# Expert blocks of 128 tokens, weights split ahead of use into DRAM, and an attention loop without a loop instruction

**Profiler page.** How to read it: one execution, slowest core, us unless ns; L and a number is a source line. 1 busy time by engine, 2 the same in 40 slices (tenths; PEclk the granted TensorE clock), 3 DMA queues, 4 the chain that set the end, 5 groups by cost and what they waited for, 6 DMA issues and landing times. The chain is left out here.

```text
span 809.9 us, 19110 instructions
## 1 busy us (share of the span) xinstructions
PE 710.5 (88%) x5631; PEld 633.6 (78%) x5631; DVE 605.9 (75%) x1217; ACT 533.9 (66%) x1062; POOL 479.4 (59%) x857
## 2 busy tenths in 40 slices
PE   3799999999869999999999435999979989899796
PEld 3799999999746767666666234999979989888795
DVE  3688788788658888888887484888758868777584
ACT  5777777777446767776675213887758777677582
POOL 3456656655544555555554356577667767676674
PEclk9899999999959999999999855999989999999899
DMA  8555555454000111111111065676646676666420
GB/s 252 187 170 170 172 169 181 159 180 131 2 1 28 37 48 40 40 40 40 41 45 41 33 214 165 208 225 225 213 149 207 233 233 213 228 208 230 137 72 1
DMA packets 62462, 108.71 MB, mean 134 GB/s; under 512 B 9521, under 2 KB 44592, under 8 KB 62416
## 3 DMA queue, kind: packets, MB, share of 16 engines
q1 hardware_dynamic: 54624, 94.55, 35.5%
q0 software_dynamic: 6976, 13.30, 5.2%
q10 hardware_dynamic: 816, 0.30, 0.1%
HBM read 98.92 MB, written 14.42 MB: 140 GB/s over the span
## 5 line engine op out<-in xcount | busy, mean ns | idle before, releaser
L136 DVE TENSOR_TENSOR w_lo<-w_in,w_hi 128x512 fp32r<-128x512 f32 x138 | 118.9, 864 | 0.0
L1145 ACT ACTIVATE hidden<-wide,b_cols 128x256 f32<-128x256 f32 x184 | 77.2, 470 | 50.5 <-PE wide L142 50.5
L140 PE MATMUL bank<-w_hi,hidden_hi 128*128 128x256 f32 x368 | 107.3, 291 | 0.0
L140 PE MATMUL wide<-slotT_hi,w_hi 128*128 128x256 f32 x368 | 105.1, 285 | 1.4 <-DVE slotT_lo L136 1.4
L141 PE MATMUL bank<-w_lo,hidden_hi 128*128 128x256 f32 x368 | 105.3, 286 | 0.0
L142 PE MATMUL bank<-w_hi,hidden_lo 128*128 128x256 f32 x368 | 105.2, 286 | 0.0
L141 PE MATMUL wide<-slotT_lo,w_hi 128*128 128x256 f32 x368 | 104.9, 285 | 0.0
L142 PE MATMUL wide<-slotT_hi,w_lo 128*128 128x256 f32 x368 | 104.7, 285 | 0.0
L385 ACT ACTIVATE dots_hi<-wide,inv_norm 128x384 fp32r<-128x384 f32 x96 | 55.8, 581 | 51.4 <-PE wide L142 47.7
L1048 POOL DMA_INDIRECT out<-finished,scatter_ids x46 | 57.8, 1257 | 47.3 <-POOL scatter_ids L1045 33.4
L814 DVE TENSOR_REDUCE neg_max<-wide 128x8 f32<-128x1024 f32 x64 | 78.1, 1222 | 9.5 <-PE wide L651 9.3
(11 more groups left out here) (202 smaller groups left out, 2154.9 us busy)
## 6 DMA issues: line engine op xcount, KB each, us to landing
w_in<-in_L_ffn_W SPq DMA_DIRECT2D x46, 1024.0 KB
xT_in<-in_xT SPq DMA_DIRECT2D x32, 512.0 KB, 3.4
xin<-in_x SPq DMA_DIRECT2D x32, 512.0 KB, 3.3
residual_rows<-row SPq DMA_DIRECT2D x32, 128.0 KB, 1.7
normed_rows<-row SPq DMA_DIRECT2D x32, 128.0 KB, 1.7
b_rows<-in_L_ffn_b SPq DMA_DIRECT2D x23, 128.0 KB
hb_all<-in_tok_wT SPq DMA_DIRECT2D x4, 256.0 KB, 6.5
qT<-max_T SPq DMA_DIRECT2D x64, 4.0 KB, 1.7
```

The costliest lines, as they stand in the source:

```text
L136: return nc.vector.tensor_tensor(dst, src, hi_part.bitcast(fp32), ALU.subtract)
L140: nc.tensor.matmul(acc, a_hi, b_hi, start=first, stop=False)
L1145: last = nc.scalar.activation(hidden[:, c, :], wide[:, p, (c % 2) * SLOT_TOKENS:(c % 2 + 1) * SLOT_TOKENS], ACT.Silu, bias=b1_cols[k][:, c ...
```

**Starting point.**

| | before |
|---|---|
| median of 3 runs | 814.52 us (814.29 to 816.93) |
| profiled execution, own time | 812.11 us |
| its span in the profile | 809.9 us |
| mean granted TensorE clock, share of 2.4 GHz | 0.943 |
| TensorE (PE) busy | 710.5 us (88%) |
| VectorE (DVE) busy | 605.9 us (75%) |
| ScalarE (ACT) busy | 533.9 us (66%) |
| GpSimd (POOL) busy | 479.4 us (59%) |
| read from and written to DRAM | 98.92 MB and 14.42 MB |

**Reference program.**

```python
def ref(x, ...):                                  # x: (32, 4, 128, 256) float32
    base, others = x[:, 0], x[:, 1:]
    dots = einsum('bsf,bntf->bnst', base, others)
    sim = dots / norm(base)[:, None, :, None] / norm(others)[:, :, None, :]
    aligned = einsum('bnst,bntf->bnsf', sim, others)
    h = concat([base, aligned]) @ W.T + b         # (32, 128, 256)
    h = h + attention(layernorm(h))               # 16 query heads of 16, one key and value head
    y = layernorm(h)
    gate = softmax(y @ Wg + bg); e = argmax(gate)
    o = silu(y @ W1[e] + b1[e]) @ W2[e] + b2[e]   # per token, its own expert
    return h + o * gate[e]
```

**Modification.** The 16 MB of expert weights are cut by the host into 64 units of 128 x 512. Each unit is loaded once, split by a copy on ScalarE and a subtraction on GpSimd, and both halves are stored to DRAM: 16 units during the token part (one every second image), 32 during the attention part (one an image), 16 during the first blocks of the expert part (three a block), each with four buffers. The expert part has 39 blocks of 128 tokens. A ring of three experts in SBUF holds split weights; an expert is loaded when the blocks of the one three before it are done. The tokens are now stationary and the weights move, 512 columns in the first product, at an address in the ring that a register gives. The hidden rows are transposed by TensorE ahead of the second product; b1 is added on VectorE. Normed and residual rows lie side by side in DRAM and come by one gather, six blocks ahead. The loops of the attention and the expert part are written out.

```diff
 def run_steps(eng, count, lag, step, unroll=2):
-    lead = -(-(lag + 2) // unroll) * unroll
-    for j in range(lead):
+    for j in range(count + lag):
         step(j // unroll, j % unroll)
-    with eng.Fori(lead // unroll, count // unroll) as i:
-        for u in range(unroll):
-            step(i, u)
-    for j in range(count // unroll * unroll, count + lag):
-        step(j // unroll, j % unroll)
...
+        def load_unit(eng, unit_in, n):
+            wait(eng, unit_lo_done, n - NU + 1)
+            eng.dma_start(unit_in[n % NU][:, :], w_units[n]).then_inc(unit_loaded[n % NU], 16)
+        def split_unit_high(act, unit_in, unit_hi, n):
+            act.wait_ge(unit_loaded[n % NU], 16 * (n // NU) + 16)
...
+            nc.scalar.copy(unit_hi[n % NU][:, :], unit_in[n % NU][:, :]).then_inc(unit_hi_done, 1)
+        def split_unit_low(gp, unit_in, unit_hi, unit_lo, n):
+            gp.wait_ge(unit_hi_done, n + 1)
+            gp.tensor_tensor(unit_lo[n % NU][:, :], unit_in[n % NU][:, :], unit_hi[n % NU][:, :].bitcast(fp32),
+                             ALU.subtract).then_inc(unit_lo_done, 1)
+        def store_unit(eng, unit_hi, unit_lo, n):
+            eng.wait_ge(unit_lo_done, n + 1)
+            for part, half in enumerate((unit_hi, unit_lo)):
+                eng.dma_start(w_split[part, n], half[n % NU][:, :].bitcast(fp32)).then_inc(unit_stored[n % NU], 16)
...
+                    if v := visit(i, u, 4, B, UNROLL2):            # attention part, sync engine
+                        store_unit(sp, unit_hi, unit_lo, FIRST + v[0])
+                    if v := visit(i, u, 0, B, UNROLL2):
+                        load_unit(sp, unit_in, FIRST + v[0])
...
+                    if v := visit(i, u, 2, B, UNROLL2):            # attention part, GpSimd
+                        split_unit_low(gp, unit_in, unit_hi, unit_lo, FIRST + v[0])
...
+                    if v := visit(i, u, 2, B, UNROLL2):            # attention part, ScalarE
+                        split_unit_high(act, unit_in, unit_hi, FIRST + v[0])
...
+                def load(e):                                       # expert part, sync engine
+                    for k in range(NU):
+                        sp.wait_ge(unit_stored[k], 32 * (E_UNITS // NU) * (e + 1))
+                    r, units = e % RING, slice(e * E_UNITS, (e + 1) * E_UNITS)
+                    for n in range(2):
+                        sp.dma_start(w_ring[:, r, n, :].rearrange("p (u c) -> p u c", c=UNIT).bitcast(fp32),
+                                     w_split[n, units].rearrange("u p c -> p u c")).then_inc(ring_loaded[r], 16)
...
+                for s in range(BLOCKS):                            # expert part, GpSimd
+                    for n in range(EARLY + PER_BLOCK * s, min(EARLY + PER_BLOCK * (s + 1), UNITS)):
+                        split_unit_low(gp, unit_in, unit_hi, unit_lo, n)
+                    gp.wait_ge(finished_ready, s + 2)
+                    gp.indirect_dma_start(out=out_rows, in_=finished[s % 2][:, :], in_offset=None,
...
+                    if s + LOOK < BLOCKS:
+                        gather(s + LOOK)
...
+                def up(s, ring):                                   # expert part, TensorE
+                    k = s % 2
+                    pe.wait_ge(slotT_lo_ready, s + 1)
+                    wait(pe, pre_ready, 2 * (s - 1))
+                    for half in range(2):
+                        for c in range(KC):
+                            cols = slice(c * HID + half * HALF, c * HID + (half + 1) * HALF)
+                            last = split_products(up_ps[k][:, half, :], slotT_hi[k][:, c, :], slotT_lo[k][:, c, :],
+                                                  w_ring[:, ring, 0, cols], w_ring[:, ring, 1, cols], c == 0, c == KC - 1)
+                        last.then_inc(up_ready, 1)
+                def hidden_transposes(s):
+                    pe.wait_ge(silu_done, s + 1)
+                    for half in range(2):
+                        wait(pe, hidden_lo_ready, 2 * (s - 1) + half + 1)
+                        for c in range(HC // 2):
+                            at = half * HALF + c * P
+                            last = nc.tensor.transpose(hiddenT_ps[half][:, c * P:(c + 1) * P], hidden[s % 2][:, at:at + P], ident[:, :])
+                        last.then_inc(hiddenT_ready, 1)
+                def down(s, ring):
+                    k = s % 2
+                    wait(pe, plus_b2_ready, s)
+                    for c in range(HC):
...
+                        cols = slice(W2_AT + c * E, W2_AT + (c + 1) * E)
+                        last = split_products(down_ps[:, 0:E], hidden_hi[k][:, c, :], hidden_lo[k][:, c, :],
+                                              w_ring[:, ring, 0, cols], w_ring[:, ring, 1, cols], c == 0, c == HC - 1)
+                    last.then_inc(down_ready, 1)
...
+                for s in range(BLOCKS + 2):
+                    if s < BLOCKS:
+                        need = pe.value_load(block_need[0:1, s:s + 1], min_val=1, max_val=NE)
+                        rings.append(pe.value_load(block_ring[0:1, s:s + 1], min_val=0, max_val=RING - 1))
+                        pe.wait_ge(experts_ready, need)
+                        up(s, rings[s])
+                    if 0 <= s - 1 < BLOCKS:
+                        hidden_transposes(s - 1)
+                    if s + 1 < BLOCKS:
+                        slot_transposes(s + 1)
+                    if 0 <= s - 2:
+                        down(s - 2, rings[s - 2])
```

More of the change, by code:

```diff
@@ L66, in tower @@
     TOKENS = B * P
[L67 to L71, removed]
+    BLOCKS = TOKENS // P + NE - 1
+    COLS = BLOCKS + BLOCKS % 2
+    FULL_BLOCKS = TOKENS // P
+    UNITS, _, UNIT = w_units.shape
+    E_UNITS = UNITS // NE
+    W_COLS = E_UNITS * UNIT
     TERMS = 6
@@ L170, in tower @@
         xnT_lo = [sb1(f"xnT_lo{k}", [P, KC, P], fp32r) for k in range(2)]
+        first_in = [sb1(f"first_in{k}", [P, UNIT]) for k in range(NU)]
+        first_hi = [sb1(f"first_hi{k}", [P, UNIT], fp32r) for k in range(NU)]
+        first_lo = [sb1(f"first_lo{k}", [P, UNIT], fp32r) for k in range(NU)]
         w_in = hb_all[:, B - NV * KC:B, :].rearrange("p (n c) e -> p n c e", n=NV)
@@ L207, in _ @@
                 load_x(1)
-                sp.dma_start(b1_in[:, :], b1.rearrange("e (c p) -> (e c) p", p=P)).then_inc(b1_loaded, 16)
-                for b in range(2, B + 2):
+                for b in range(2, B + 7):
                     if b < B:
@@ L212, in _ @@
                         load_xT(b)
+                    if b % 2 == 0 and b <= B:
+                        load_unit(sp, first_in, b // 2 - 1)
+                    if b % 2 == 1 and b >= 7:
+                        store_unit(sp, first_hi, first_lo, (b - 7) // 2)
+                for k in range(NU):
+                    sp.wait_ge(unit_stored[k], 32 * (FIRST // NU))
             @block.gpsimd
@@ L409, in _ @@
                         x_high(t + 2)
+                    if t < B and t % 2 == 1:
+                        split_unit_high(act, first_in, first_hi, t // 2)
                 nc.scalar.preload_act_table(ACT.Exp)
@@ L887, in tower @@
         front.close()
[L888 to L910, removed]
@@ L911, in tower @@
-        w1_hi_ready, w1_lo_ready = sem("w1_hi_ready"), sem("w1_lo_ready")
-        w2_hi_ready, w2_lo_ready = sem("w2_hi_ready"), sem("w2_lo_ready")
-        rows_cleared, gather_ids_ready, scatter_ids_ready = sem("rows_cleared"), sem("gather_ids_ready"), sem("scatter_ids_ready")
+        RING, LOOK = 3, 6
+        W2_AT = KC * HID
+        w_ring = sb("w_ring", [P, RING, 2, W_COLS], fp32r)
+        b1_ring = sb("b1_ring", [P, RING, HID])
+        b2_ring = sb("b2_ring", [P, RING, E])
+        rows_in = [sb(f"rows_in{j}", [P, 2 * E]) for j in range(LOOK)]
@@ new lines, in tower @@
+        slotT_hi, slotT_lo = pair("slotT_hi", [P, KC, P], fp32r), pair("slotT_lo", [P, KC, P], fp32r)
+        pre, hidden = pair("pre", [P, HID]), pair("hidden", [P, HID])
+        hidden_hi, hidden_lo = pair("hidden_hi", [P, HC, P], fp32r), pair("hidden_lo", [P, HC, P], fp32r)
+        plus_b2, finished = pair("plus_b2_", [P, E]), pair("finished", [P, E])
+        block_need = sb("block_need", [1, BLOCKS], i32)
+        block_ring = sb("block_ring", [1, BLOCKS], i32)
+        expert_end = sb("expert_end", [1, NE], i32)
@@ L914, in tower @@
+        ring_loaded = [sem(f"ring_loaded{r}") for r in range(RING)]
+        experts_ready = sem("experts_ready")
+        gathered = [sem(f"gathered{j}") for j in range(LOOK)]
+        scattered = [sem(f"scattered{k}") for k in range(2)]
+        rows_cleared = sem("rows_cleared")
         slotT_ready, slotT_hi_ready, slotT_lo_ready = sem("slotT_ready"), sem("slotT_hi_ready"), sem("slotT_lo_ready")
-        picks_ready, up_ready, down_ready = sem("picks_ready"), sem("up_ready"), sem("down_ready")
@@ L919, in tower @@
[L919 to L923, removed]
+        HALF = HID // 2
```

(142 more changed lines are left out.)

301 lines of the change are left out of this document (81 added, 220 removed).

**Forecast.** TensorE was taken to set the time where the change acts. From 814.5 us, 23 went for the experts, 3 for the first block and 3 for the attention part, and 1 was added for the token part: 786 us, range 762 to 812.

**After the run.** Change in run time: +2.9%.

The changed kernel is slower: 839.07 us (median of 4 runs, 837.3 to 841.02) against 814.81 us for the kernel before (4 runs), a ratio of 1.0294 with a 95% interval of 1.0271 to 1.0318.

What follows compares the result with a forecast made beforehand.

Steps and rivals of the forecast that it cites:

- The blocks of the expert part are bound by TensorE, and take 7.3 us instead of a share of 13.28 us for two: Expert part: 12 matmuls of 512 columns, 24 of 256 and 10 transposes take 2.9 + 2.9 + 1.5 = 7.3 us a block.
- 23 had been forecast: Expert part: the experts were put at 282 us, 23 us less than before.
- the 285 of the sum: Expert part: thirty-nine blocks take 285 us dense on TensorE, against 305 us before.
- Nothing else holds the blocks: Expert part: blocks priced by TensorE's dense time, 285 us, with only a remark that some waits will stay.
- Writing the attention loop out returns 3 us, after 768 KB of transfers a step have eaten part of 5: Attention part: at most 5 us back from writing out the loop, 3 us counted after unit copies and transfers.
- The loss named there in passing: Attention part: unit copies on ScalarE and GpSimd and 768 KB of transfers a step may eat part of 5 us.
- the limit of 5 us: Attention part: writing the loop out returns at most 0.21 us x 24 = 5 us.
- The step of 6.43 us: Attention part before the change: TensorE's step inside an iteration, set against 6.64 us on the mean of the loop.
- The first expert block starts 3 us sooner, since rows come with one gather and weights lie ready: Start of the expert part: first block some 3 us sooner, its rows by one gather and its weights ready.
- The gather six blocks ahead removes the wait for rows: Expert part: gathering six blocks ahead, with no copied index, should remove the wait for rows, 17.5 us before.
- The token part loses 0 to 2 us: Token part: stays TensorE-bound and loses 0 to 2 us to the added transfers.
- The strongest way to slower: Expert part: an unhidden 57 ns register operation per matmul, 80 us over 39 blocks, ending near 866 us; slower 0.16.

**Why the prediction was wrong.**

The forecast was 786 us, in a range of 762 to 812; measured were 839.07.

The main cause of the measured outcome is the place of the added work in queues that are worked off in order. It cost about 18 us in the attention part and 25 us in the first expert blocks, more than the restructured blocks gave back. With the sync engine issuing the units' transfers behind the row maxima, GpSimd's subtraction moved one block sooner and one unit a block instead of three, all work kept, the kernel took 791.6 us against 811.39 us for the kernel before (ratio 0.976, 0.9713 to 0.9807), where the change as it was had 1.0294.

Step by step:

- *The blocks of the expert part are bound by TensorE, and take 7.3 us instead of a share of 13.28 us for two.* The mechanism was right and the size too high: an undisturbed block takes 6.71 us. The wide matmuls start every 0.23 us, not 0.24, and eight transposes take 0.87 us, 0.11 each and not 0.15. With the units split in that part left out it took 287.7 us against 313.1 before, 25.4 us less, where 23 had been forecast; with them, one a block and subtracted a block sooner, 293.9 us. That 25.4 meets 23 is in part luck. Thirty-nine blocks of 6.71 us are 262 us, not the 285 of the sum; without these units a wait for a later expert's weights took about 7.5 us more, and the end of the kernel, from where its last block would be over, some 18.5 us, and the sum had no term for either.
- *Nothing else holds the blocks.* This step failed. The sum had no term for the units split during the first blocks, as though work on engines with spare time were free. ScalarE and GpSimd were busy for 32% and 38% of the stretch from 520 to 600 us and yet held TensorE. ScalarE waited to store a unit until GpSimd had subtracted it; the subtraction stood in GpSimd's queue behind the scatter of TensorE's last finished block; and the copies that TensorE's next block needs stood in ScalarE's queue behind that store. Leaving those units out shortened the expert part by 32.3 us; only moving GpSimd's subtraction ahead of the scatter, with the same work, by 25.0 us. The Trainium skill has the rule behind this in "PSUM — Partial Sum Buffer", section "Engine vs sequencer instructions": "ScalarE/VectorE/GpSimdE queues are strict FIFO". The trace agrees: hidden rows that were transposed by 539.6 us were copied by ScalarE at 548.87 us, right behind a unit's copy that had waited. Part of the 32.3 us is TensorE's clock: behind its idle stretches of 5.5 to 8.7 us the granted clock was 0.50 (1.2 GHz) for most of the next block's wide matmuls, and twelve of them took 4.6 to 5.3 us instead of 2.76.
- *Writing the attention loop out returns 3 us, after 768 KB of transfers a step have eaten part of 5.* This step failed too. The loss named there in passing was the larger effect: from its first query copy to its last gate logits the attention part grew by 15.8 us. What cost was not the bytes but their place: with the same bytes issued behind the row maxima rather than ahead of them, the part took 231.1 and 232.0 us in two kernels, against 233.6 before the change and 249.3 with it. So the writing out with the units together is worth 1.6 to 2.5 us, once the 4 KB transfers that TensorE waits for are not behind 1 MB of others (four transfers of 256 KB). That this is near 3 is luck, since the limit of 5 us came from a misread row. The step of 6.43 us was taken from 339.78 us, where the row has two transposes: they are the last two of a group of four that starts at 339.56. The whole group, and the same one a step later, in the kernel before:

```profile
339.56 0.61 PE L675 MATMUL bank<-ident,pvT 128*128 128x128 f32 x4
346.21 0.61 PE L675 MATMUL bank<-ident,pvT 128*128 128x128 f32 x4
```

  That step takes 6.65 us, no less than the mean of 6.64. Written out, with the units' transfers behind the maxima, most steps take 6.57 us, which is 1.6 us in 24 steps.
- *The first expert block starts 3 us sooner, since rows come with one gather and weights lie ready.* It started 3.0 us later after the sort. The weights did lie ready: the four loads of the first expert had landed by 494.3 us. But the sync engine tells TensorE that the first expert is there only after it has issued the loads of three, and that lasted until 515.4 us; TensorE started at 515.6, having waited 5.5 us for that. This is again work that stands in a queue ahead of what TensorE waits for. The rows came no sooner either: TensorE waited for them 8.1 us in one place, where before it was 8.5 us in two, and the transfer engines were full meanwhile (busy share 1.05 from 500 to 515 us). This was read from traces, and no run changed it. TensorE's wait for rows ahead of the first slot, 460 to 500 us of the kernel before (us in total, times, longest):

```profile
PE bank L1120 <- DMA normed<-normed_rows,gather_ids: 8.5, 2, 5.4
```

- *The gather six blocks ahead removes the wait for rows.* Right: before, TensorE waited 17.5 us for rows from 540 to 760 us; after, none beyond the first block.
- *The token part loses 0 to 2 us.* Right: the attention part starts at 225.6 to 228.1 us in five traces with the units, at 225.8 without.
- *The strongest way to slower is a register operation for each matmul, whose moving operand now has its address from a register, 2.1 us a block.* It did not happen. Matmuls with such an address start every 0.12 us like those before. The kernel was slower by another way.

The sum priced engine time and bytes. What the added work would wait for, and what stands behind it in its queue, it did not ask of any queue, and the busy shares of before (ScalarE 66%, GpSimd 59%) could not tell.

**What to carry to other kernels.**

Background work is free only if each of its waits is over before its engine comes to it: write down for every added instruction what it waits for and which instruction of the main line stands behind it in the same queue. Where two engines hand background work to each other, one of them must run a step ahead, or the pair turns a pipeline into a round trip for each block (14.6 us here for a block of 6.7). Small transfers that an engine waits for go ahead of large ones in the issuing queue. Work that is spread is better spread thinly: subtracted a block sooner, one unit a block over 16 blocks left the early blocks 6.7 us apart, where three a block over 6 left them up to 10.0 us apart. The whole expert part gained only 1.1 us by that (293.9 against 295.0 us), and TensorE then waited 8.8 us for later experts' weights, against 5.3. And a row at the edge of a timeline's window can be a part of a group: a step is measured from whole groups.

**What the runs showed of the hardware.**

One instruction can hold the sync engine for long while it issues: in the kernel after, the broadcast of a 4 KB row of b1 to 128 partitions took 4.1 to 9.4 us of the queue. The loads of the third expert:

```profile
497.52 7.81 SPq L1015 DMA_DIRECT2D w_ring<-w_split  x2
505.37 9.43 SPq L1017 DMA_DIRECT2D b_ring<-in_L_ffn_b  x1
514.85 0.56 SPq L1018 DMA_DIRECT2D b_ring<-in_L_ffn_b  x1
```

The issue of the two 2 MB weight loads took 1.01 us in all for the first expert and 7.81 us for the third, when earlier loads were still under way. The Trainium skill, in "DMA: Bandwidth & Descriptors", section "Issuing engines are not separate DMA queues", calls the time to initiate a transfer "usually small relative to the DMA itself". Here it was not: 9.43 us, where the median landing of these broadcasts was 15.3 us.

A split matmul of 512 columns costs 0.23 us in these traces where two of 256 cost 0.24, weight loads included, and a moving operand whose address comes from a register costs no more than one at a fixed address: 0.12 us for 256 columns in both kernels.
